# A written-out last step with the gate merged into it, spread banks for the last feed-forward, Silu as one activation, and new orders of issue

## What was changed

The loop stops before the last step (`STEADY`), and step 47, all that lags behind it, and the final gate are written out in an order of their own on every engine; `gate_phase` is gone. In the written-out part the last pair's output projection, mean, variance, three feed-forward and three gate matmuls and the down projection write to banks that the attention step no longer uses (`last_bank`), the decays alternate between two banks (`decay_bank`), and the last four of the 16 products with C go from POOL to DVE (`z_hc_last`). Silu, for the mamba side's x1 and g and for the final gate, is one ACT activation; before it took three ACT passes and five POOL operations, or, in the gate phase, exp, add, reciprocal and product. x1 of a batch and g of the batch before now share one table load and one load back. The orders of calls in the loop are others on every engine and on the DMA queue (all calls are the same ones but for Silu), `hb` has 9 buffers for 8, and `x` is read again into the space of `wqkv`.

```diff
-NH = 8
+NH = 9
 FIRST_TO_LAST = range(-2, STEPS + 9)
+STEADY = range(-2, LAST)
...
+        last_bank = {"w_out": X[:, 0], "mean": X[:, 1], "var": R[1], "gelu0": R[0], "gate0": X[:, 0], "gelu1": X[:, 1],
+                     "gate1": R[1], "gelu2": C0, "gate2": R[0], "down": X[:, 0]}
+
+        def c_bank(kind, s):
+            return last_bank[kind] if s == LAST - 1 else C0
+
+        def centered(s):
+            return AB[:, 8 * STEPS % NAB, :].rearrange("p (b t) -> p b t", b=2) if s == LAST - 1 else xc[:]
+
+        def c_pair(kind, s):
+            return c_bank(kind, s).rearrange("p (b t) -> p b t", b=2)
+
+        def o_bank(s):
+            return R2[:, :, 0:SEQ] if s == LAST else OB
+
+        def decay_bank(s, j):
+            return T if s == LAST_B and j >= 9 and j % 2 == 1 else M
+
+        def opened(p):
+            return (sq, qc)[p // 2][:, p % 2].rearrange("p (b t) -> p b t", b=2)
+
+        def written(p):
+            return XV[:, p].rearrange("p b t n -> p (b t n)") if p < 2 else qn[:, p - 2]
+
         def flat(x):
...
-            def z_exp_x(s):
-
-                if not is_batch(s):
+            def z_silu(s):
+
+                if not (is_batch(s) or s == STEPS):
                     return
                 b = s // BSTEP
-                act.wait_ge(conv_done, b + 1)
+                if b < NB:
+                    act.wait_ge(conv_done, b + 1)
+                    act.activation(x1s[:], x1s[:], ACT.Silu).then_inc(x1_done, 1)
                 if b > 0:
-                    act.wait_ge(g_done, b)
-                link(act.activation(se[:], x1s[:], ACT.Exp, scale=-1.0))
-                link(act.activation(sr[:], se[:], ACT.Ln, bias=1.0))
-                act.activation(sr[:], sr[:], ACT.Exp, scale=-1.0).then_inc(e0_done, 1)
-
-            def z_exp_g(s):
-                if not is_batch(s):
-                    return
-                b = s // BSTEP
-                act.wait_ge(g_copied, 2 * b + 2)
-                act.wait_ge(delta_done, b + 1)
-                link(act.activation(se[:], gs[:], ACT.Exp, scale=-1.0))
-                link(act.activation(sr[:], se[:], ACT.Ln, bias=1.0))
-                act.activation(sr[:], sr[:], ACT.Exp, scale=-1.0).then_inc(e1_done, 1)
+                    act.wait_ge(g_copied, 2 * b)
+                    act.activation(gs[:], gs[:], ACT.Silu).then_inc(g_done, 1)
+                act.preload_act_table_set(LN_EXP)
 
...
+            def gate_silu(p):
+
+                if p == 0:
+                    act.wait_ge(ss_done, 8 * STEPS)
+                if p == 2:
+                    act.wait_ge(rs_done, 8 * STEPS)
+                for h in range(2):
+                    q = slice(h * DH, (h + 1) * DH)
+                    act.wait_ge(rf_done, STEPS - NB + 2 * p + h + 1)
+                    act.activation(opened(p)[q], XT[q, 2 * p:2 * p + 2, h:h + SEQ], ACT.Silu).then_inc(gsilu_done, 1)
+
+            def exp_tables():
+                act.preload_act_table_set(LN_EXP)
...
+            def gate_turn(p):
+
+                pe.wait_ge(gmul_done, p + 1)
+                if p == 0:
+                    pe.wait_ge(scan_done, LAST_Z + 16)
+                elif p == 1:
+                    pe.wait_ge(yg_done, NB)
+                else:
+                    pe.wait_ge(gadd_done, p - 1)
+                for j in range(4):
+                    mm = pe.transpose((T, Y)[p % 2][:, j * P:(j + 1) * P], opened(p)[:, j // 2, j % 2 * P:(j % 2 + 1) * P], ident[:])
+                mm.then_inc(gt_full, 1)
...
+            def z_hc_last(j):
+
+                _, _, half = chunk(j)
+                dve.wait_ge(scan_done, LAST_Z + j + 1)
+                h = hb[:, (LAST_Z + j) % NH]
+                dve.tensor_tensor(h, h, BC[:, 1, half:half + 1, :].broadcast_to([P, DBLK, SEQ]), ALU.mult).then_inc(hc_last, 1)
+
+            def gate_mul(p):
+
+                dve.wait_ge(gsilu_done, 2 * p + 2)
+                dve.wait_ge(st_done, 2 * p + 2)
+                dve.tensor_tensor(opened(p), opened(p), ST[:, 2 * p:2 * p + 2, :], ALU.mult).then_inc(gmul_done, 1)
+
+            def gate_add(p):
+
+                dve.wait_ge(gt_full, p + 1)
+                if p == 0:
+                    dve.wait_ge(gx_in, 16)
+                    dve.wait_ge(v_full, 4 * STEPS)
+                    dve.wait_ge(rs_done, 8 * STEPS)
+                dve.tensor_tensor(written(p), (T, Y)[p % 2][:], wqkv[:, p * 512:(p + 1) * 512], ALU.add).then_inc(gadd_done, 1)
...
-            def silu(x, done):
-
-                link(pool.tensor_scalar(se[:], se[:], 1e30, 1.0, ALU.min, ALU.add))
-                link(pool.tensor_tensor(se[:], se[:], sr[:], ALU.mult))
-                link(pool.tensor_scalar(se[:], se[:], -1.0, 2.0, ALU.mult, ALU.add))
-                link(pool.tensor_tensor(sr[:], se[:], sr[:], ALU.mult))
-                pool.tensor_tensor(x, x, sr[:], ALU.mult).then_inc(done, 1)
-
-            def z_silu_x(s):
-                if not is_batch(s):
-                    return
-                pool.wait_ge(e0_done, s // BSTEP + 1)
-                silu(x1s[:], x1_done)
-
-            def z_silu_g(s):
-                if not is_batch(s):
-                    return
-                b = s // BSTEP
-                pool.wait_ge(e1_done, b + 1)
-                silu(gs[:], g_done)
-
             def z_delta(s):
 
                 if not is_batch(s):
...
+            turn(LAST, 0)
+            value(LAST, 2)
+            values_out(LAST - 1, 3)
+            turn(LAST, 1)
+            value(LAST, 3)
+            z_sum(LAST_B, 0)
+            scores(LAST, 0)
+            turn(LAST, 2)
+            turn(LAST, 3)
+            scores(LAST, 1)
+            turn_p(LAST, 0)
+            turn(LAST, 4)
+            turn(LAST, 5)
+            values_out(LAST, 0)
+            scores(LAST, 2)
+            turn_p(LAST, 1)
+            turn(LAST, 6)
+            turn(LAST, 7)
+            values_out(LAST, 1)
+            scores(LAST, 3)
+            w_gelu(LAST - 3, 0)
+            turn_p(LAST, 2)
+            values_out(LAST, 2)
+            w_out(LAST - 1, 0)
+            w_gelu(LAST - 3, 1)
+            w_out(LAST - 1, 1)
+            turn_p(LAST, 3)
+            w_gelu(LAST - 3, 2)
+            w_out(LAST - 1, 2)
+            values_out(LAST, 3)
+            w_gate(LAST - 3, 0)
+            w_out(LAST - 1, 3)
+            mean_x(LAST - 1)
+            w_gate(LAST - 3, 1)
+            z_sum(LAST_B, 1)
+            w_gate(LAST - 3, 2)
+            var_x(LAST - 1)
+            w_down(LAST - 3)
+            w_gelu(LAST - 1, 0)
+            w_gate(LAST - 1, 0)
+            w_gelu(LAST - 1, 1)
+            w_gate(LAST - 1, 1)
+            w_gelu(LAST - 1, 2)
+            w_gate(LAST - 1, 2)
+            z_sum(LAST_B, 2)
+            w_down(LAST - 1)
+            gate_turn(0)
+            z_sum(LAST_B, 3)
+            z_out(LAST_B)
+            gate_turn(1)
+            gate_turn(2)
+            gate_turn(3)
 
...
```

One of the reorderings of the loop, ACT's, in part:

```diff
-            for i in FIRST_TO_LAST:
+            for i in STEADY:
                 copy_qk(i, 0)
                 copy_o(i - 1, 3)
                 copy_qk(i, 1)
+                z_decay(i - 6, 8)
                 copy_v(i, 2)
+                z_decay(i - 8, 14)
                 copy_v(i, 3)
-                scale_x(i - 3)
-                z_decay(i - 6, 8)
-                z_decay(i - 8, 14)
+                z_decay(i - 5, 5)
                 copy_qk(i, 2)
                 expo(i, 0)
                 square(i + 1, 0)
+                copy_qk(i, 3)
                 z_tap(i + 2)
-                copy_qk(i, 3)
                 z_decay(i - 6, 9)
-                z_decay(i - 3, 0)
+                scale_x(i - 3)
+                square(i + 1, 1)
+                z_copy_dbc(i - 1)
                 z_decay(i - 8, 15)
-                square(i + 1, 1)
-                z_copy_dx(i - 1)
-                z_decay(i - 5, 5)
                 copy_p(i, 0)
                 square(i + 1, 2)
```

The end of DVE's written-out order:

```diff
+            norm_x(LAST - 1)
+            res_ff(LAST - 3)
+            z_scan(LAST_B, 11)
+            z_scan(LAST_B, 12)
+            z_scan(LAST_B, 13)
+            z_hc_last(12)
+            gate(LAST - 1, 0)
+            z_scan(LAST_B, 14)
+            z_hc_last(13)
+            gate(LAST - 1, 1)
+            z_scan(LAST_B, 15)
+            z_hc_last(14)
+            gate(LAST - 1, 2)
+            z_hc_last(15)
+            gate_mul(0)
+            gate_mul(1)
+            z_gate(LAST_B)
+            res_ff(LAST - 1)
+            z_state(LAST_B)
+            gate_add(0)
+            gate_mul(2)
+            gate_mul(3)
+            gate_add(1)
+            gate_add(2)
+            gate_add(3)
```

More of the change, by code:

```diff
@@ L73 @@
 T_BEFORE, X_BEFORE, M_BEFORE = befores(T_ORDER), befores(X_ORDER), befores(M_ORDER)
+before = ("turn_p", 3, LAST - 1)
+for kind, n in (("turn", 0), ("turn", 1), ("turn", 2), ("turn", 3), ("turn_p", 0), ("turn", 4),
+                ("turn", 5), ("turn_p", 1), ("turn", 6), ("turn", 7), ("turn_p", 2), ("turn_p", 3)):
```

(176 more changed lines are left out.)

377 lines of the change are left out of this document (158 added, 219 removed).

## The program it belongs to

```python
# mamba block
h = x * rsqrt(mean(x * x) + EPS) * rms_w
x1, g = split(h @ in_W + in_b)
x1 = silu(causal_conv4(x1) + conv_b)
delta, Bm, Cm = split(x1 @ dbc_W + dbc_b)
delta = softplus(delta @ dup_W + dup_b)
hs = scan(hc = exp(delta * A) * hc + delta * Bm * x1)
y = silu(g) * einsum(hs, Cm)
state = y @ out_W + out_b + residual
# six layers on the other side
x = shift_tokens(x); x = attn_layer(x) + x          # q, k normalised and rotated, softmax(8 q k) v, @ Wo
xn = layernorm(x); a, gate = split(xn @ W1 + b1)
x = (a * gelu(gate)) @ W2 + b2 + x
# both meet
out = silu(x) * state + input_x
```

## The kernel as it stood

| | |
|---|---|
| time, median of 3 | 1866.39 us (1864.24 to 1867.16) |
| profiled execution, its own time | 1867.1 us |
| its span | 1865.3 us, 73996 instructions |
| PE busy | 1708.2 us (92%) |
| DVE busy | 1600.2 us (86%) |
| POOL busy | 1529.6 us (82%) |
| ACT busy | 1256.5 us (67%) |
| granted TensorE clock, 494 to 785 us | 1.00 |
| the same, 1800 to 1820 us | 0.53 |
| HBM read, written | 19.22 MB, 1.05 MB |
| POOL operations of Silu, each of five, x16 | 1.92, 1.27, 0.62, 1.28, 1.27 us |
| ACT table load | 1.28 us |

### One profiled run, no edit

How to read it: one execution, slowest core, us unless ns; L and a number is a source line. 1 busy time by engine, 2 the same in 40 slices (tenths; PEclk the granted TensorE clock), 3 DMA queues, 4 the chain that set the end, 5 groups by cost and what they waited for, 6 DMA issues and landing times. The chain is left out here.

```text
span 1865.3 us, 73996 instructions
## 1 busy us (share of the span) xinstructions
PE 1708.2 (92%) x30944; PEld 984.5 (53%) x30944; DVE 1600.2 (86%) x2736; ACT 1256.5 (67%) x2339; POOL 1529.6 (82%) x1348
## 2 busy tenths in 40 slices
PE   3789999999999999999999999999999999999862
PEld 2355555555555555555555555555555555555520
DVE  5758998989988898999889899899989889898746
ACT  3567676677786676776776776766767677767630
POOL 1767889989898888988898898988899798988730
PEclk9999999999999999999999999999999999999975
DMA  3113132232213222142312322231222323023111
GB/s 107 33 39 82 40 74 75 62 72 49 68 31 89 68 56 60 38 92 60 85 43 51 83 55 67 56 84 42 61 67 62 83 56 72 22 59 67 45 24 45
DMA packets 95607, 113.14 MB, mean 61 GB/s; under 512 B 42334, under 2 KB 61548, under 8 KB 95276
## 3 DMA queue, kind: packets, MB, share of 16 engines
q1 hardware_dynamic: 95276, 108.41, 24.8%
HBM read 19.22 MB, written 1.05 MB: 11 GB/s over the span
## 5 line engine op out<-in xcount | busy, mean ns | idle before, releaser
L1311 POOL TENSOR_TENSOR AB<-qc,qn 128x512 f32<-128x512 f32 x384 | 497.8, 1302 | 52.9 <-DVE qn L1105 52.5
L1322 POOL TENSOR_TENSOR AB<-AB,rinv 128x512 f32<-128x512 f32 x384 | 403.8, 1066 | 19.6 <-DVE rinv L1128 19.6
L559 PE MATMUL bank<-wqkv,XT 128*128 128x512 f32 x768 | 398.7, 607 | 9.4 <-DVE qn L1105 9.2
L844 ACT ACTIVATE qkT<-bank 128x512 f32<-128x512 f32 x384 | 228.5, 595 | 130.9 <-PE bank L584 128.7
L1329 POOL TENSOR_TENSOR Pb<-Pb,p_rden 128x512 f32<-128x512 f32 x192 | 200.6, 1045 | 128.8 <-DVE p_rden L1149 123.0
L835 ACT ACTIVATE sq<-bank 128x512 f32<-128x512 f32 x384 | 227.7, 593 | 109.4 <-PE bank L559 89.4
L1105 DVE TENSOR_TENSOR qc<-bank,rt 128x512 f32<-128x512 f32 x384 | 260.6, 679 | 31.8 <-POOL AB L1311 20.0
L584 PEld LDWEIGHTS bank<-ident,AB 128*128 128x128 f32 x1536 | 176.8, 141 | 161.9 <-issue 123.8
L1105 DVE TENSOR_TENSOR qn<-bank,rt 128x512 f32<-128x512 f32 x384 | 261.2, 680 | 0.0
L1112 DVE TENSOR_REDUCE ssq<-sq 128x8 f32<-128x512 f32 x384 | 252.3, 666 | 1.1 <-ACT sq L835 0.3
L584 PE MATMUL bank<-ident,AB 128*128 128x128 f32 x1536 | 240.2, 279 | 9.8 <-POOL AB L1322 5.3
(11 more groups left out here) (137 smaller groups left out, 2655.1 us busy)
## 6 DMA issues: line engine op xcount, KB each, us to landing
V<-V SPq DMA_DIRECT2D x672, 64.0 KB
rep<-du SPq DMA_DIRECT2D x64, 512.0 KB, 4.8
wqkv<-in_Wqkv SPq DMA_DIRECT2D x36, 256.0 KB, 3.7
XV<-XT SPq DMA_DIRECT2D x96, 64.0 KB
wo<-in_Wo SPq DMA_DIRECT2D x6, 512.0 KB, 4.2
BC<-BC SPq DMA_DIRECT2D x8, 256.0 KB
w<-in_W SPq DMA_DIRECT2D x6, 341.0 KB, 5.0
BC<-BC SPq DMA_DIRECT2D x8, 128.0 KB
```

What stands on the lines that cost most here:

```text
L559: pe.matmul(R[u % 2][:], XT[:, s % NB, (u % 2) * P:(u % 2 + 1) * P], wqkv[:, (u // 2) * 512:(u // 2 + 1) * 512], start=True, stop=True).th ...
L844: act.activation(qkT[:, g % 2, :, WIN + tl * P:WIN + (tl + 1) * P], T.rearrange("p (c t) -> p c t", c=4), ACT.Copy).then_inc(qkT_done, 1)
L1311: pool.tensor_tensor(AB[:, n % NAB, :], qc[:, u % 2, :], qn[:, u % 2, :], ALU.add).then_inc(rs_done, 1)
L1322: pool.tensor_tensor(o, o, r, ALU.mult).then_inc(nm_done, 1)
```

## Forecast, written ahead of the run

TensorE was taken to set the pace in the steady part, with most gain at the end: 47 us there, 5 in the last attention step, 10 for relief and new orders, giving 1804 us, range 1776 to 1824.

## On the chip

Change in run time: -4.1%.

The changed kernel takes 1788.99 us (median of 4 runs, 1786.70 to 1791.65) against 1866.78 us for the kernel before (median of 4 runs, 1864.24 to 1867.44): a ratio of 0.9586, 95% interval 0.957 to 0.9603, 78 us less. The profiled execution has a span of 1784.9 us, 80.4 us less than the 1865.3 us before, and it is this difference that the traces can split.

What follows compares the result with a forecast made beforehand.

Steps and rivals of the forecast that it cites:

- The tail behind the last attention output: After the output at 1776.8 us, 88.5 us with hardly any overlap; 47 us were to go.
- output projection: In the tail, sixteen matmuls taking 7.1 us; written out, only the last group is left, about 5 us less.
- feed-forward: In the tail, 1795.7 to 1812.8 us, matmuls alternating with Gelu and gate in one bank; own banks save 5 us.
- what follows the down projection: From 1818.4 to 1865.3 us, 47 us of late scans, mamba output and gate; about 10 left, 37 go.
- called fixed: In the tail, residual, mean, variance and normalisation (11.8 us) and the down projection (5.5 us) were to stay.
- six pairs of feed-forward matmuls back to back: In the tail, with banks of their own the matmuls run without gaps at about 2 us each.
- The last attention step: GpSimd idles about 5 us before each probability product there; the step was to lose 5 us.
- GpSimd is not what bounds: Silu in one activation removes five GpSimd operations sixteen times, about 102 us, from an engine that does not set the pace.
- ScalarE's trade of passes for table loads: For Silu, ScalarE gives up passes for table loads of 1.28 us each, claimed to be even.
- relief and new orders together: In the steady part, TensorE's idle time is under 3%, so only 10 us were counted, start included.
- The strongest way to a slower kernel: In 48 steps the new orders make TensorE wait 1.5 us more each, 72 us, giving 1876 us; slower: chance 0.03.
- last step and tail: At the kernel's end, 47 us from the tail plus 5 from the last attention step, 52 us.

## Afterwards

### Why the prediction was right in sign and size, and where a step of it failed

The main cause of the measured outcome is twofold, and about even. The written-out end with the gate merged into it gives 40 to 42 us: with the same new loop and the old end the kernel took 1830.67 us, with the new end 1788.99. The new orders of calls in the loop, with Silu off GpSimd, give 38.0 us (1868.63 to 1830.67), and most of that is the orders: with about as much work as was removed put back on GpSimd as single idle operations the kernel still took 1840.84 us (ratio 0.984 to the kernel before on its chip), while Silu as one activation in the old orders gave nothing, 1869.45 against 1868.63 us. The new orders need Silu's blocks gone from GpSimd's queue all the same: with the blocks left in them, at the two places that were tried, the kernel took 1919.38 us.

- **The tail behind the last attention output: 88.5 us, of which 47 were forecast to go.** Right in total: 44.1 us are left, 44.4 went. Term by term, output projection 5 forecast and 4.3 measured; feed-forward 5 and 4.3; what follows the down projection 37 and 35.7 (11.2 us left where 10 were listed). Nothing that was called fixed moved by over 1 us. This part was worked out by listing which instructions must still come one after the other, and taking their durations from the rows.
- **In that tail, six pairs of feed-forward matmuls back to back at about 2 us each, 12 us.** The stretch took 12.9 us, but not in this way, so the near match is luck. Five pairs did run back to back and were done by 1762.4 us, after 6.1 us: four of the six took 1.02 to 1.09 us each, at the higher clock. ScalarE came to the first Gelu only at 1762.76, behind its last decays, which waited for VectorE's scans, and a table load; VectorE did the last gate product at 1768.40, behind scans and products with C. TensorE waited 1.07 and 3.61 us for them, 4.7 in all, as much as before between the six pairs (4.9). So by the chain in the trace scans, Gelu and gate products set the length of this stretch, and not the matmuls.
- **The last attention step: 5 us less.** Wrong: it got 4.6 us longer, 41.3 against 36.7. The idle times of GpSimd in it were read as free to be closed, but the written-out order puts projection and feed-forward matmuls of earlier pairs in front of the last transposes. With a decay on ScalarE moved behind the copy that it held up, the time stayed at 1790.38 us; what came 2 us earlier waited 2 us longer in TensorE's queue. That those matmuls are the cause is read from the timeline and not shown by a run.
- **GpSimd is not what bounds, so Silu's 102 us give next to nothing.** Right, and more strictly than it was put: alone it gave 0.9999 (0.9988 to 1.0009). The engine lost 92.5 us of busy time in 1455 us, and its wait for the softmax denominator took it up (88.1 us before, 182.5 then). The Trainium skill says (Perfetto Trace Analysis, section Identifying the Most-Contended Engine) that one should work on the engine with the highest occupancy first, and that for TensorE matmul occupancy is no good measure of how close it is to its limit. By occupancy TensorE is that engine here, 97% against VectorE's 90% and GpSimd's 89%, and the run, which relieved GpSimd and gained nothing, agrees with it.
- **ScalarE's trade of passes for table loads is even.** Right: 1256.5 against 1257.4 us busy. The table load took 1283 ns in every place, which is what the Trainium skill gives for it (ScalarE activation tables: per-element evaluation and per-set limits, section What a function is on this engine, "one ACT_TABLE_LOAD (1283 ns) apart").
- **The loop: 10 us for relief and new orders together.** This is the step that failed, in size: 39.8 us. It rested on TensorE's idle share of one window, 8 of 291 us, and took a fifth of it, without a reason for the fifth. That window was the best of five such stretches. Over the whole loop TensorE was idle for 64.7 of 1680.9 us (3.8%), and the new orders brought that to 32.5 of 1641.1 (2.0%). The busy time of the same matmuls fell only from 1616 to 1609 us, so four fifths of the loop's gain came out of idle time that was there to be read. The step should have allowed for about half of the 65 us, and not for 10.
- **The strongest way to a slower kernel: new orders that make TensorE wait 1.5 us more per step, 1876 us.** It did not come about here, but the mechanism is real: the same orders with a 6.4 us block of GpSimd work twice per batch made the kernel 1919.38 us. With idle blocks of 5.7 us in their place, in front of a softmax product that TensorE waits for, the loop grew by 73.7 us for some 90 us of work. Of that, 44.6 us were TensorE waiting and 29.1 us the same matmuls running slower; behind one wait of 3.50 us the granted clock was 0.66 for 5 us. In the old orders the blocks cost nothing. So it is the place of the work, or the length of its pieces, and not its amount, that decides: with the work put back as single operations GpSimd was busier than before (1300.44 against 1289.91 of 1455 us), and the loop was 27.1 us shorter.

The Trainium skill says (Trainium Architecture — The Big Picture, section Inside one NeuronCore) that each engine has its own instruction stream and that engines meet only at semaphores. The timeline of one block shows what follows from it: a product whose input was ready at 1632.90 us started at 1636.27, as earlier entries of the same stream came first.

The prediction of 1804 us lay 15 us above the 1789 measured: 30 us too little for the loop, about 12 too much for last step and tail (52 forecast, 39.8 measured), and some 3 us by which time and span differ in what they lost.

What stays open: which engine's new order carries the gain in the loop. The five orders and the order of one bank hang on each other, and none was run by itself. Nor was a kernel run in which only the place or only the cutting up of GpSimd's work changed. The traces show where TensorE's waits went: for the softmax product 26.1 to 3.8 us, and its weight loads' wait for the copy of q and k, the largest with a named cause, as follows in the trace after (before: 109.1 us in 141 waits), though a weight load may wait while the matmul before it still runs:

```profile
PEld bank L660 <- ACT qkT L988: 42.8, 63, 0.8
```

### What to carry to other kernels

- An end that runs serially can be forecast to a few us by listing what must follow what, with durations from the timeline; but check each stretch afterwards, as a right sum can hide a wrong chain (12.9 us of feed-forward here, set by scans and Gelu and not by the matmuls). A loop that one engine fills to 96% must be read over its whole length: the idle 3.8% of 1681 us was 65 us, half of it to be had.
- Work taken off an engine that has slack is worth nothing until the order around it changes. Ask where in the queue it sits: blocks of 6.4 us cost nothing in a hole, and blocks of 5.7 us cost 4.6 us each in front of an operation that the bounding engine is about to need. As single operations, half of them at another place, the same work cost about a tenth of its length.
- When a loop's orders are made anew together with a change in load, test the load alone and put the load back alone. Taking it off gave 0 us here, and putting it back cost 9 or 74 us of loop, depending on how it lay.

### What the runs showed of the hardware

- The clock in the tail. Before, the granted clock was 0.50 from 1796 to 1813 us and again from 1830 us on, where TensorE worked 12.1 of 17 and 4.5 of 35 us; the six pairs of feed-forward matmuls took 2.0 to 2.1 us each. After, it was 0.87 from 1756 to 1770 us, with TensorE working 9.0 of 14 us, and four of the six pairs took 1.02 to 1.09 us. So the tail as written out also ran mostly at the higher of the two levels (2.4 GHz). The forecast did not count this, and in the feed-forward stretch little of it reached the time, as TensorE waited there for Gelu and gate products. The windows before, then after:

```profile
1796.00:1813.00 17.00, 12.14 (x13) 2.57 (x13) 2.42 (x4) 5.19 (x7) 0.00 (x0) 0.50 0.00 0
...
1830.00:1865.00 35.00, 4.46 (x16) 2.85 (x16) 26.29 (x25) 2.39 (x4) 0.00 (x0) 0.50 0.22 60
```

```profile
1756.00:1770.00 14.00, 9.01 (x22) 3.34 (x23) 11.45 (x20) 8.53 (x14) 1.80 (x2) 0.87 0.00 0
```

- The clock in the loop. Behind a wait of 3.50 us the granted clock was 0.66 for 5 us, and four matmuls of 128x512 took 3.36 us in a row, where in the loop without the blocks four of them with no wait in front (at 1565.66 us) took 1.88 us. In the loop with sixteen blocks the same matmuls took 29.1 us more than in the loop without them, at a granted clock of 0.98 for 1.00.
- GpSimd's price for 128x512 f32 goes by the operation and its operands: clamp and add 1.92 us, multiply and add with two constants 0.62, a product of two tiles 1.27, and a product of a tile with itself 1.04 us.
